# One 1024-wide subtraction for the low part of a tile of exponentials, in place of two 512-wide ones around a maximum

## The chip, the cores and the metric

One NeuronCore of a Trainium2 chip runs the whole kernel. The metric is device time in microseconds (us) of one execution, the median of several runs.

## The reference, cut to what matters

The input is a batch of 8 images of 512 channels and 32 x 32 = 1024 positions. Two layers follow each other, in fp32:

```
# layer 0, per image: 8 heads of 64 channels
xn   = group_norm(x)
q, k, v = split(qkv_w @ xn)              # per head 64 x 1024 each
attn = softmax(scale * q^T k)            # 1024 x 1024 per head
h    = attn applied to v                 # 64 x 1024 per head
y    = proj_w @ h + proj_b + x
# layer 1, per image: one head over all 512 channels
q = k = Wq @ y + bq
out = gamma * (softmax(q^T k) applied to (Wv @ y + bv)) + y
```

The change touches layer 0's head loop alone.

## The kernel before, in words

The kernel gets fp32 accuracy out of reduced-precision matmuls by splitting each operand into a high part (what the fp32r type keeps) and a low part (the fp32 value less the high part), and multiplying the parts that matter. The exponentials of the attention are split in the same way: ScalarE writes `eh`, the exponential rounded to fp32r, then writes the full exponential back in place into PSUM, and VectorE subtracts the two and writes the low part `el`.

**The loop.** Images run one after the other. In an image a prologue makes the values of all heads and the queries and keys of the first heads. Then comes the head loop: 8 heads (`h`) of 8 steps (`j`), tile number `i = 8 h + j`. A tile is 128 partitions by 1024 columns: two key tiles of 128 keys against one half (512) of the queries. The tile's scores fill both 512-column banks of a PSUM pair, `s0` for even and `s1` for odd steps. After the heads come the output projection and layer 1.

**What sets the order.** Each engine has its own program, written out by hand, and engines wait for each other by semaphores. Nothing reorders them. The function `image` of the tensor program and the function `image` of the vector program walk the same `h`, `j`.

**PSUM.** Four pairs of banks: `ps_s0`, `ps_s1` (scores), `ps_acc` (the attention applied to values), and `ps_misc`, whose two halves are separate buffers named `m0` and `m1`. `m0` takes the query/key projection of a later head, which is spread over steps (three matmuls a step, lines 1382 to 1384, four steps to one filling), and from the last step of head 5 on the first part of the output projection. `m1` takes the maxima: to subtract a row's maximum in the softmax the kernel makes the scores once more, transposed, with queries on the partitions (line 1434), and VectorE reduces them along the row (line 1104). Each step makes them for one tile of queries, seven tiles ahead (`MAX_AHEAD`), in two halves of 512 keys. Both halves go through the one bank `m1`: the second half's matmul must wait until VectorE has reduced the first half, and the next step's first half until VectorE has reduced the second. From the second step of head 7 on there are no maxima left.

A semaphore `filled[...]` counts fillings of a buffer, `drained[...]` counts its emptyings; `drained[s0]` and `drained[s1]` are raised by the last instruction that reads the tile of exponentials.

**TensorE's step** (13 matmuls of 512 columns where the step has a part of a query/key projection): the first maximum; the four score matmuls of the next tile (lines 1440, 1441; the first of them waits until the bank pair has been drained of the tile before last); the tile's high part applied to the values (two of line 1500), with the second maximum between the two; the previous tile's low part applied to the values (two of line 1540); three matmuls of a projection. Steps 0 and 4 have two more (lines 1549, 1551, a sum of exponentials that GpSimd made), and step 7 two of line 1488. Thus steps 0, 4 and 7 have 15 matmuls and the others 13. In head 7 line 1500's work is done by lines 1517 and 1518, two matmuls each time. These are TensorE's rows in the kernel before, from the projection's part of a head's step 3 to the low part in its step 4, with their waits; the change leaves them as they are. `w_v` stands for the third of the three buffers of queries and keys, which lie in that tile:

```order
L1382 MATMUL ps_misc<-xh,w_qk 128x512 [waits m0_drained]
L1383 MATMUL ps_misc<-xl,w_qk 128x512
L1384 MATMUL ps_misc<-xh,w_qk 128x512
L1434 MATMUL ps_misc<-k_hl,q_hh 128x512 [waits m1_drained]
L1440 MATMUL ps_s<-w_v 128x512 [waits s1_drained]
L1441 MATMUL ps_s<-w_v,k_h 128x512
L1440 MATMUL ps_s<-w_v 128x512
L1441 MATMUL ps_s<-w_v,k_h 128x512
L1500 MATMUL ps_acc<-eh,v_all 128x512 [waits e_hi,a_taken]
L1434 MATMUL ps_misc<-k_hl,q_hh 128x512 [waits m1_drained]
L1500 MATMUL ps_acc<-eh,v_all 128x512
L1540 MATMUL ps_acc<-el,v_all 66x512 [waits s1_drained]
```

Three waits on VectorE stand there: `m0_drained` (step 3, and step 7, in heads 0 to 5: a projection starts to refill the bank that VectorE has just read), `m1_drained` (each maximum) and `s0_drained` or `s1_drained` (each tile of scores).

**VectorE's step** reduces the first maximum (`row_max`, `only=0`); in steps 1 and 5 it makes the row maxima of four tiles (`full_max`, line 1111), which SyncE then sends on by a DMA; it subtracts bank 0's half of the tile (`head_exp_lo(h, j, 0)`, line 1159); in steps 3 and 7 it makes the low part of a finished query/key projection (`lo_qk`, line 1093) or, in every other step around head 6, adds a finished part of the output projection (`add_proj`, line 1170); it reduces the second maximum (`only=1`); it subtracts bank 1's half (`head_exp_lo(h, j, 1)`), which raises `drained[s0]` or `drained[s1]`. In step 2 a reciprocal of denominators follows (line 1179).

ScalarE's exponentials of a tile (lines 844 and 847) come ahead of VectorE's subtractions: `e_full` counts the full ones. GpSimd adds up tiles of `eh`.

Of the kernel before, what the change touches and what calls it, by code (L numbers as in the profile page):

```python
# [10 lines left out]
ST = N // P  # L11
# [10 lines left out]
F32 = mybir.dt.float32  # L22
F32R = mybir.dt.float32r
ALU = mybir.AluOpType
# [3 lines left out]
S = ("s0", "s1")  # L28
MISC = ("m0", "m1")
LAST = HEADS - 1  # L30
TILES = HEADS * ST + NH * ST
# [50 lines left out]
def unit_of(i):  # L82

    h, j = divmod(i, ST)
    if h + 2 < HEADS and j < 7:
        return ("qk", h + 2, 0, j + 1) if j < KT - 1 else ("qk", h + 2, 1, j - KT + 1)
    if h + 3 < HEADS:
        return ("qk", h + 3, 0, 0)
    if 0 <= i - PROJECT_FROM < 2 * len(PROJECT):
        return (*PROJECT[(i - PROJECT_FROM) // 2], (i - PROJECT_FROM) % 2)  # L90
# [6 lines left out]
def max_of(h, j):  # L97

    i = h * ST + j + MAX_AHEAD
    return divmod(i, ST) if i < HEADS * ST else None  # L100
# [116 lines left out]
def attention_kernel(nc, x, wqk, wv, wv1, wp, wq1, pb, norm_w, norm_b, bv1, bq1, gamma, group, out):  # L217
    with ExitStack() as ctx:
        def sb(name, shape, dt=F32):
            return ctx.enter_context(nc.sbuf_tensor(name, shape, dt))  # L220

        def sem(name):
            return ctx.enter_context(nc.semaphore(name))
# [31 lines left out]
        eh = [sb(f"eh{i}", [P, N], F32R) for i in range(2)]  # L255
        el = [sb(f"el{i}", [P, N], F32R) for i in range(2)]
# [25 lines left out]
        bank = {n: ctx.enter_context(nc.psum_tensor(f"ps_{n}", [P, N], F32)) for n in ("s0", "s1", "acc", "misc")}  # L282

        filled = {n: sem(f"{n}_filled") for n in USES}
        drained = {n: sem(f"{n}_drained") for n in USES}
# [16 lines left out]
        e_hi, e_full, hi_done, pv_done = sem("e_hi"), sem("e_full"), sem("hi_done"), sem("pv_done")  # L302
# [12 lines left out]
        def half(n):  # L315
            return slice(n * HALF, (n + 1) * HALF)

        def rows_of(h):
            return slice(D * (h % 2), D * (h % 2) + D)
# [36 lines left out]
        def tail_columns(i):  # L356

            n, piece = PIECES[i]
            return slice((1 - n) * HALF + piece.start, (1 - n) * HALF + piece.stop)

        def tail_queries(i):
            n, piece = PIECES[i]
            return slice(n * HALF + piece.start, n * HALF + piece.stop)
# [651 lines left out]
        def _(dve):  # L1015
            for n in drained:
                dve.sem_inc(drained[n], 1)
            for i in range(KT):
                c = slice(i * N, (i + 1) * N)
# [70 lines left out]
            def lo_qk(im, h, n):  # L1090
                s, c, ps = slot_of(h), half(n), misc(pair_of(("qk", h, n)))
                dve.wait_ge(qk_hi, im * HEADS * NH + h * NH + n + 1)
                drain(nc.vector.tensor_tensor(q_lm[s][:, c], ps, q_hh[s][:, c].bitcast(F32), ALU.subtract), ("qk", h, n))

            def row_max(im, h, t, only=None):
                for n, (pair, what) in enumerate(max_uses(h, t)):
                    if only not in (None, n):
                        continue
                    wait_filled(im, what)
                    if pair == "acc":  # L1100
                        ps = bank["acc"][:].rearrange("p (a n) -> p a n", a=NH)
                        drain(nc.vector.reduce_max(mx_half[h % 2][:, t, :], ps, AX_X), what)
                    else:
                        drain(nc.vector.reduce_max(mx_half[h % 2][:, t, n : n + 1], misc(pair), AX_X), what)  # L1104

            def full_max(im, h, n):
                for t in (n * QT + QT - 2, n * QT + QT - 1):
                    pair, what = max_uses(h, t)[-1]
                    dve.wait_ge(drained[pair], use(im, what, done=1))
                tiles = slice(n * QT, (n + 1) * QT)  # L1110
                nc.vector.reduce_max(mx[h % 2][:, tiles], mx_half[h % 2][:, tiles, :], AX_X).then_inc(max_ready, 1)
# [27 lines left out]
            def image(b, last):  # L1139
# [11 lines left out]
                        el[i % 2][:, 0:width], src, eh[i % 2][:, 0:width].bitcast(F32), ALU.subtract  # L1151
                    ).then_inc(emptied, 1)

                def head_exp_lo(h, j, a):
                    i, c = h * ST + j, half(a)
                    if a == 0:
                        dve.wait_ge(e_full, b * TILES + i + 1)
                        dve.wait_ge(pv_done, 1 + b * TILES + max(i - 1, 0))
                    low = nc.vector.tensor_tensor(el[i % 2][:, c], bank[S[j % 2]][:, c], eh[i % 2][:, c].bitcast(F32), ALU.subtract)  # L1159
                    if a:  # L1160
                        low.then_inc(drained[S[j % 2]], 1)

                def add_proj(m, n):
                    what = ("proj", m, n)
                    wait_filled(b, what)
                    if what == PROJECT[0]:
                        dve.wait_ge(mid_loaded, 16 * (b + 1) * KT)
                    x_part = x_mid[:, m, half(n)]
                    drain(
                        nc.vector.scalar_tensor_tensor(  # L1170
                            out=x_part, in0=misc("m0"), scalar=pb_c[:, m : m + 1], in1=x_part, op0=ALU.add, op1=ALU.add
                        ),
                        what,
                    )

                def invert_denominators(h):
                    for n in range(NH):
                        dve.wait_ge(den_spread[n], 16 * (b * LAST + h + 1))
                    nc.vector.reciprocal(rden_c[:], den_c[:]).then_inc(rden_ready, 1)

                def normalise_piece(i):
                    n, piece = PIECES[i]
                    r, c = rows_of(LAST), tail_columns(i)
                    ps = bank["acc"][:, half(n)]
                    if i == 0:

                        dve.wait_ge(add_lo, (b + 1) * UNITS)
                    if i == FIRST_PIECES:

                        dve.wait_ge(h_lo, (b + 1) * LAST)  # L1190
                    link(nc.vector.reciprocal(hf[r, c], ps[D:P, piece]))
                    nc.vector.tensor_tensor(hf[r, c], ps[0:D, piece], hf[r, c], ALU.mult).then_inc(
                        drained["acc"] if i == len(PIECES) - 1 else tail_scaled, 1
                    )

                for h in range(HEADS):
                    for j in range(ST):
                        maximum = max_of(h, j)
                        if maximum:
                            row_max(b, *maximum, only=0)  # L1200
                        if j == 1:
                            full_max(b, h, 1)
                        if j == 5 and h < LAST:
                            full_max(b, h + 1, 0)
                        head_exp_lo(h, j, 0)
                        work = unit_of(h * ST + j - 1)
                        if work and work[:4:3] == ("qk", KT - 1):
                            lo_qk(b, *work[1:3])
                        if work and work[:4:3] == ("proj", 1):
                            add_proj(*work[1:3])  # L1210
                        if maximum:
                            row_max(b, *maximum, only=1)
                        head_exp_lo(h, j, 1)
                        if h and j == 2:
                            invert_denominators(h - 1)
                        if h == LAST and j >= QT:
                            if j == QT:
                                dve.wait_ge(pv_done, 1 + b * TILES + LAST * ST + QT)
                            normalise_piece(j - QT)
# [28 lines left out]
                r, c, q = rows_of(LAST), tail_columns(len(PIECES) - 1), tail_queries(len(PIECES) - 1)  # L1248
# [102 lines left out]
            for b in range(B):  # L1351
                image(b, b == B - 1)
                if b + 1 < B:
                    prologue(b + 1, PROLOGUE)
# [426 lines left out]
```

## Time and profile before

| | |
|---|---|
| median of 3 runs | 2805.45 us (2802.34 to 2807.01) |
| the profiled execution, its own time | 2808.24 us |
| its span in the trace | 2806.2 us |
| TensorE busy | 2744.7 us, 98% of the span |
| weight loads busy | 2159.0 us, 77% |
| VectorE busy | 2172.9 us, 77% |
| ScalarE busy | 1705.3 us, 61% |
| GpSimd busy | 1447.9 us, 52% |
| granted TensorE clock, mean | 0.997 |

PE is TensorE, PEld its weight loads, DVE VectorE, ACT ScalarE, POOL GpSimd, SP SyncE. A matmul's recorded end is modelled and overlaps the next matmul, so the distance between the starts of matmuls tells more than their busy time. In the timeline each row has the start in us from the span's start, the duration in us, the engine, the source line, and output<-inputs; in brackets, how long the engine had been idle before and who ended that.

### The profile page before, as it was taken

How to read it: one execution, taken by the hardware profiler on the slowest of the kernel's cores; microseconds unless marked ns; L12 is line 12 of the kernel's file. 1: busy time of each engine (PE TensorE's matmuls, PEld its weight loads, DVE VectorE, ACT ScalarE, POOL GpSimd, SP SyncE). 2: the span in 40 equal slices, each digit the busy share in tenths (PEclk: the TensorE clock that was granted, in tenths of full speed). 3: DMA queues.
4: the chain of work that ended last, by engine and by line, in shares of the span. 5: the costliest groups of instructions: out<-in, count | busy, mean ns of one | idle time of the engine just before them, and what ended most of it. 6: DMA issues, size and time to landing. Idle time of an engine off the chain costs nothing.

```text
span 2806.2 us, 35869 instructions
## 1 busy us (share of the span) xinstructions
PE 2744.7 (98%) x11600; PEld 2159.0 (77%) x11600; DVE 2172.9 (77%) x3454; ACT 1705.3 (61%) x2251; POOL 1447.9 (52%) x1143
## 2 busy tenths in 40 slices
PE   5999999999999999999999999999999999999997
PEld 4777887778877788777887778877788777877786
DVE  4788768887688877888768887688876887768875
ACT  3677437774377743776437864478644775458753
POOL 2687027870188602885038940388313882148811
PEclk9999999999999999999999999999999999999999
DMA  8353323533235322353124441254313443135420
GB/s 308 94 129 94 115 76 78 130 93 105 76 87 138 102 79 76 99 137 102 68 83 118 113 130 38 84 127 126 114 36 96 123 123 103 46 89 136 106 61 31
DMA packets 171354, 285.55 MB, mean 102 GB/s; under 512 B 71584, under 2 KB 71712, under 8 KB 167712
## 3 DMA queue, kind: packets, MB, share of 16 engines
q1 hardware_dynamic: 171168, 283.25, 36.7%
q8 instruction: 94, 1.54, 0.2%
q14 instruction: 92, 0.75, 0.1%
HBM read 135.08 MB, written 28.02 MB: 58 GB/s over the span
## 4 chain that ended last, share of the span: by engine, by line
PE 94%; DMA 2%; DVE 1%; ACT 1%; POOL 1%; issue 1%; SPq 1%; POOLq 0%; DVEq 0%; ACTq 0%
PE ps_s L1440 11%; PE ps_s L1441 9%; PE ps_misc L1434 8%; PE ps_acc L1540 7%; PE ps_acc L1500 7%; PE ps_misc L1382 6%; PE ps_misc L1384 6%; PE ps_misc L1383 6%; PE ps_s L1383 4%; PE ps_s L1382 4%; PE ps_s L1384 4%; PE ps_acc L1701 2%; PE ps_misc L1701 2%; PE ps_acc L1692 2%; PE ps_acc L1691 2%; PE ps_misc L1691 2%
## 5 line engine op out<-in xcount | busy, mean ns | idle before, releaser
L844 ACT ACTIVATE eh<-ps_s 128x1024 fp32r<-128x1024 f32 (+1 forms) x640 | 602.2, 941 | 473.3 <-PE ps_s L1441 466.0
L1104 DVE TENSOR_REDUCE mx_half<-ps_misc 128x1 f32<-128x512 f32 x992 | 681.0, 690 | 242.1 <-PE ps_misc L1434 212.2
L1159 DVE TENSOR_TENSOR el<-ps_s,eh 128x512 fp32r<-128x512 f32 x1024 | 694.3, 681 | 38.7 <-ACT ps_s L847 37.9
L847 ACT ACTIVATE ps_s<-ps_s 128x1024 f32<-128x1024 f32 (+1 forms) x640 | 599.2, 936 | 0.0
L721 POOL TENSOR_TENSOR e_add<-e_add,eh 128x512 f32<-128x512 f32 x336 | 433.5, 1290 | 84.9 <-ACT eh L844 67.1
L1440 PE MATMUL ps_s<-q_hh,k_hl 128*128 128x512 f32 x896 | 369.7, 413 | 10.7 <-DMA q_lm<-mx 7.6
L1441 PE MATMUL ps_s<-q_lm,k_h 65*128 65x512 f32 x896 | 356.5, 398 | 0.0
L1500 PE MATMUL ps_acc<-eh,v_all 128*128 128x512 f32 x896 | 355.0, 396 | 0.0
L721 POOL TENSOR_TENSOR hf<-hf,eh 128x512 f32<-128x512 f32 x224 | 289.1, 1291 | 17.6
L1434 PE MATMUL ps_misc<-k_hl,q_hh 128*128 128x512 f32 x736 | 289.5, 402 | 1.2 <-DVE mx_half L1104 1.2
L1540 PE MATMUL ps_acc<-el,v_all 128*66 128x512 f32 x896 | 279.6, 393 | 0.0
L1434 PEld LDWEIGHTS ps_misc<-k_hl,q_hh 128*128 128x128 f32 x736 | 224.6, 309 | 42.1 <-issue 4.3
L833 ACT ACTIVATE v_all<-ps_s 128x512 fp32r<-128x512 f32 x128 | 76.5, 598 | 295.8 <-PE ps_s L1384 295.8
L1382 PE MATMUL ps_misc<-xh,w_qk 128*128 128x512 f32 x576 | 233.3, 405 | 11.1 <-DVE xl L1069 9.4
L1383 PE MATMUL ps_misc<-xl,w_qk 128*128 128x512 f32 x576 | 227.6, 395 | 0.0
L1384 PE MATMUL ps_misc<-xh,w_qk 128*128 128x512 f32 x576 | 227.5, 395 | 0.0
L1440 PEld LDWEIGHTS ps_s<-q_hh,k_hl 128*128 128x128 f32 x896 | 169.4, 189 | 74.7 <-DVE el L1159 18.7
L691 POOL TENSOR_TENSOR gm<-gm 128x4 f32<-128x4 f32 x8 | 8.1, 1019 | 423.8 <-DVE gm L1057 423.8
L803 POOL TENSOR_TENSOR x_mid<-hl_f,x_mid 128x512 f32<-128x512 f32 x32 | 54.2, 1707 | 303.0 <-DVE hl_f L1282 303.0
L718 POOL TENSOR_TENSOR e_add<-eh 128x512 f32<-128x512 f32 x56 | 72.4, 1292 | 261.3 <-ACT eh L844 258.2
L1383 PE MATMUL ps_s<-w_v,xh 128*128 128x512 f32 x512 | 200.4, 391 | 0.0
L1382 PE MATMUL ps_s<-w_v,xh 128*128 128x512 f32 x512 | 200.3, 391 | 0.0
(175 smaller groups left out, 5643.0 us busy)
## 6 DMA issues: line engine op xcount, KB each, us to landing
w_qk<-qk_hl SPq DMA_DIRECT2D x70, 512.0 KB, 4.5
w_v<-v_hl SPq DMA_DIRECT2D x22, 1024.0 KB, 5.6
x_in<-in_x SPq DMA_DIRECT2D x8, 2048.0 KB, 8.5
x_mid<-in_x SPq DMA_DIRECT2D x32, 512.0 KB, 4.0
out<-x_mid SPq DMA_DIRECT2D x16, 1024.0 KB, 4.4
ha_other<-ha SPq DMA_DIRECT2D x112, 128.0 KB, 3.3
ha<-rden_row SPq DMA_DIRECT2D x112, 128.0 KB, 3.2
k_hl<-q_hh SPq DMA_DIRECT2D x96, 128.0 KB, 2.3
```

The lines of the kernel that those rows point to most:

```text
L721: added(nc.gpsimd.tensor_tensor(total, total, e[:, half(a)].bitcast(F32), ALU.add))
L844: nc.scalar.activation(eh[i % 2][:, 0:width], src, ACT.Exp, scale=scale).then_inc(e_hi, 1)
L847: nc.scalar.activation(src, src, ACT.Exp, scale=scale).then_inc(e_full, 1)
L1104: drain(nc.vector.reduce_max(mx_half[h % 2][:, t, n : n + 1], misc(pair), AX_X), what)
L1159: low = nc.vector.tensor_tensor(el[i % 2][:, c], bank[S[j % 2]][:, c], eh[i % 2][:, c].bitcast(F32), ALU.subtract)
L1382: nc.tensor.matmul(ps, w_high, m_high, start=start, stop=False)
L1383: nc.tensor.matmul(ps, w_high, m_low, start=False, stop=False)
L1384: return nc.tensor.matmul(ps, w_low, m_high, start=False, stop=stop)
L1434: last = nc.tensor.matmul(ps, q_hh[s][:, queries], k_hl[s][:, half(n)], start=True, stop=True)
L1440: nc.tensor.matmul(ps, k_hl[s][:, keys], q_hh[s][:, half(n)], start=True, stop=False)
L1441: return nc.tensor.matmul(ps, k_h1[h % 2][0 : D + 1, keys], q_lm[s][0 : D + 1, half(n)], start=False, stop=True)
L1500: last = nc.tensor.matmul(a_bank, head_high_v(h, key), eh[i % 2][:, half(a)], start=t == 0 and a == 0, stop=t == QT - 1 and a == 1)
```

## The change

VectorE's two subtractions of a tile become one over both banks (128 x 1024), and it stands where the first of the two stood. So the low part of a projection, the addition of a projection's part and the second maximum now come behind the whole subtraction, and no instruction is left between the second maximum of a step and the first maximum of the next (but for the reciprocal in step 2). `drained[s0]` and `drained[s1]` are raised ahead of the second maximum. Nothing else moves; other engines' programs and all DMAs are the same. VectorE has 512 instructions fewer (8 images x 64 tiles).

```diff
-                def head_exp_lo(h, j, a):
-                    i, c = h * ST + j, half(a)
-                    if a == 0:
-                        dve.wait_ge(e_full, b * TILES + i + 1)
-                        dve.wait_ge(pv_done, 1 + b * TILES + max(i - 1, 0))
-                    low = nc.vector.tensor_tensor(el[i % 2][:, c], bank[S[j % 2]][:, c], eh[i % 2][:, c].bitcast(F32), ALU.subtract)
-                    if a:
-                        low.then_inc(drained[S[j % 2]], 1)
+                def head_exp_lo(h, j):
+                    i = h * ST + j
+                    dve.wait_ge(e_full, b * TILES + i + 1)
+                    dve.wait_ge(pv_done, 1 + b * TILES + max(i - 1, 0))
+                    nc.vector.tensor_tensor(el[i % 2][:], bank[S[j % 2]][:], eh[i % 2][:].bitcast(F32), ALU.subtract).then_inc(
+                        drained[S[j % 2]], 1
+                    )
...
-                        head_exp_lo(h, j, 0)
+                        head_exp_lo(h, j)
                         work = unit_of(h * ST + j - 1)
                         if work and work[:4:3] == ("qk", KT - 1):
                             lo_qk(b, *work[1:3])
...
                             add_proj(*work[1:3])
                         if maximum:
                             row_max(b, *maximum, only=1)
-                        head_exp_lo(h, j, 1)
```

VectorE's order in steps 2 and 3 of a head (the reciprocal ends step 2). Before:

```order
L1104 TENSOR_REDUCE mx_half<-ps_misc 128x1 [waits m1_filled]
L1159 TENSOR_TENSOR el<-ps_s,eh 128x512 [waits pv_done,e_full]
L1104 TENSOR_REDUCE mx_half<-ps_misc 128x1 [waits m1_filled]
L1159 TENSOR_TENSOR el<-ps_s,eh 128x512
L1179 RECIPROCAL rden_c<-den_c 128x8 [waits den_spread1,den_spread0]
L1104 TENSOR_REDUCE mx_half<-ps_misc 128x1 [waits m1_filled]
L1159 TENSOR_TENSOR el<-ps_s,eh 128x512 [waits pv_done,e_full]
L1093 TENSOR_TENSOR q_lm<-ps_misc,q_hh 128x512 [waits qk_hi]
L1104 TENSOR_REDUCE mx_half<-ps_misc 128x1 [waits m1_filled]
L1159 TENSOR_TENSOR el<-ps_s,eh 128x512
```

With the change, the same two steps and the first maximum of step 4 (the last row's second instruction; lines behind the edit are one less, `x2` is two instructions in a row that read alike):

```order
L1158 TENSOR_TENSOR el<-ps_s,eh 128x1024 [waits pv_done,e_full]
L1104 TENSOR_REDUCE mx_half<-ps_misc 128x1 [waits m1_filled]
L1178 RECIPROCAL rden_c<-den_c 128x8 [waits den_spread1,den_spread0]
L1104 TENSOR_REDUCE mx_half<-ps_misc 128x1 [waits m1_filled]
L1158 TENSOR_TENSOR el<-ps_s,eh 128x1024 [waits pv_done,e_full]
L1093 TENSOR_TENSOR q_lm<-ps_misc,q_hh 128x512 [waits qk_hi]
L1104 TENSOR_REDUCE mx_half<-ps_misc 128x1 [waits m1_filled] x2
```

The projection's low part (line 1093) and the second maximum have moved behind the whole subtraction, and two maxima now stand side by side.

VectorE's order in step 1 of head 6, where a part of the output projection is added, and the first instructions of step 2. Before:

```order
L1104 TENSOR_REDUCE mx_half<-ps_misc 128x1 [waits m1_filled]
L1111 TENSOR_REDUCE mx<-mx_half 128x4 [waits m1_drained]
L1159 TENSOR_TENSOR el<-ps_s,eh 128x512 [waits pv_done,e_full]
L1170 SCALAR_TENSOR_TENSOR x_mid<-ps_misc,cols,x_mid 128x512 [waits mid_loaded,m0_filled]
L1104 TENSOR_REDUCE mx_half<-ps_misc 128x1 [waits m1_filled]
L1159 TENSOR_TENSOR el<-ps_s,eh 128x512
L1104 TENSOR_REDUCE mx_half<-ps_misc 128x1 [waits m1_filled]
L1159 TENSOR_TENSOR el<-ps_s,eh 128x512 [waits pv_done,e_full]
```

With the change, from the subtraction of step 1 to the end of step 2:

```order
L1158 TENSOR_TENSOR el<-ps_s,eh 128x1024 [waits pv_done,e_full]
L1169 SCALAR_TENSOR_TENSOR x_mid<-ps_misc,cols,x_mid 128x512 [waits mid_loaded,m0_filled]
L1104 TENSOR_REDUCE mx_half<-ps_misc 128x1 [waits m1_filled] x2
L1158 TENSOR_TENSOR el<-ps_s,eh 128x1024 [waits pv_done,e_full]
L1104 TENSOR_REDUCE mx_half<-ps_misc 128x1 [waits m1_filled]
L1178 RECIPROCAL rden_c<-den_c 128x8 [waits den_spread1,den_spread0]
```

Here the addition (line 1170, now 1169) and the second maximum have moved behind the second half of the subtraction.

## Rows read from the trace of the kernel before

**Rows 1.** The page: busy time and share of the span.
```profile
PE 2744.7 (98%) x11600; PEld 2159.0 (77%) x11600; DVE 2172.9 (77%) x3454; ACT 1705.3 (61%) x2251; POOL 1447.9 (52%) x1143
```

**Rows 2.** Waits of the weight loads: who waited for whom, us, times, longest.
```profile
PEld ps_s L1440 <- DVE el L1159: 23.3, 82, 0.5
...
PEld ps_misc L1382 <- DVE q_lm L1093: 10.7, 32, 0.4
...
PEld ps_misc L1434 <- DVE mx_half L1104: 0.2, 1, 0.2
```

**Rows 3.** Groups of VectorE instructions: busy us, mean ns, idle before and releaser.
```profile
L1159 DVE TENSOR_TENSOR el<-ps_s,eh 128x512 fp32r<-128x512 f32 x1024 | 694.3, 681 | 38.7 <-ACT ps_s L847 37.9
L1104 DVE TENSOR_REDUCE mx_half<-ps_misc 128x1 f32<-128x512 f32 x992 | 681.0, 690 | 242.1 <-PE ps_misc L1434 212.2
```

**Rows 4.** Timeline, TensorE: one instruction of step 0 in heads 1, 2, 6, 7.
```profile
799.68 0.39 PE L1549 MATMUL ps_acc<-e_high,block 128*66 128x512 f32 x1
825.81 0.39 PE L1549 MATMUL ps_acc<-e_high,block 128*66 128x512 f32 x1
...
930.61 0.39 PE L1549 MATMUL ps_acc<-e_high,block 128*66 128x512 f32 x1
...
958.27 0.39 PE L1549 MATMUL ps_acc<-e_high,block 128*66 128x512 f32 x1
```

**Rows 5.** Timeline, TensorE, head 1: first maximum of steps 5 and 6.
```profile
813.21 0.39 PE L1434 MATMUL ps_misc<-w_v 128*128 128x512 f32 x1
...
816.22 0.40 PE L1434 MATMUL ps_misc<-w_v 128*128 128x512 f32 x1
```

**Rows 6.** Timeline, head 1, step 3 and the start of step 4.
```profile
806.28 0.40 PE L1434 MATMUL ps_misc<-w_v 128*128 128x512 f32 x1
...
806.71 0.69 DVE L1104 TENSOR_REDUCE mx_half<-ps_misc 128x1 f32<-128x512 f32 x1 [0.22 <-PE ps_misc L1434]
...
807.32 0.68 DVE L1159 TENSOR_TENSOR el<-ps_s,eh 128x512 fp32r<-128x512 f32 x1
...
807.92 0.68 DVE L1093 TENSOR_TENSOR q_lm<-ps_misc,q_hh 128x512 fp32r<-128x512 f32 x1
...
808.52 0.68 DVE L1104 TENSOR_REDUCE mx_half<-ps_misc 128x1 f32<-128x512 f32 x1
...
808.65 0.19 PEld L1382 LDWEIGHTS ps_misc<-xh,w_qk 128*128 128x128 f32 x1 [0.33 <-DVE q_lm L1093]
...
808.99 0.40 PE L1383 MATMUL ps_misc<-xl,w_qk 128*128 128x512 f32 x1
...
809.12 0.68 DVE L1159 TENSOR_TENSOR el<-ps_s,eh 128x512 fp32r<-128x512 f32 x1
...
809.85 0.19 PEld L1440 LDWEIGHTS ps_s<-q_hh,k_hl 128*128 128x128 f32 x1 [0.29 <-DVE el L1159]
```

**Rows 7.** Timeline, VectorE: a 1024-wide reduction and the next instruction, without a wait.
```profile
1005.58 1.21 DVE L1102 TENSOR_REDUCE mx_half<-ps_acc 128x2 f32<-128x1024 f32 x1
1006.71 0.68 DVE L1104 TENSOR_REDUCE mx_half<-ps_misc 128x1 f32<-128x512 f32 x1
```

**Rows 8.** Timeline, head 0, steps 0 and 1: a first maximum that waited.
```profile
772.85 0.68 DVE L1104 TENSOR_REDUCE mx_half<-ps_misc 128x1 f32<-128x512 f32 x1
...
773.64 0.31 PEld L1434 LDWEIGHTS ps_misc<-k_hl,q_hh 128*128 128x128 f32 x1 [0.56 <-issue]
...
774.30 0.69 DVE L1104 TENSOR_REDUCE mx_half<-ps_misc 128x1 f32<-128x512 f32 x1 [0.17 <-PE ps_misc L1434]
```

**Rows 9.** Timeline, VectorE: step 1 of head 6.
```profile
932.11 0.15 DVE L1111 TENSOR_REDUCE mx<-mx_half 128x4 fp32r<-128x8 f32 x1
932.18 0.68 DVE L1159 TENSOR_TENSOR el<-ps_s,eh 128x512 fp32r<-128x512 f32 x1
932.78 0.74 DVE L1170 SCALAR_TENSOR_TENSOR x_mid<-ps_misc,cols,x_mid 128x512 f32<-128x512 f32 x1
933.44 0.68 DVE L1104 TENSOR_REDUCE mx_half<-ps_misc 128x1 f32<-128x512 f32 x1
```

## The prediction

> **What bounds the kernel now.** I read the page's busy shares first [rows 1]: TensorE has 98% of the span, VectorE 77%, and 98% says only that matmuls overlap. The second view, the waits of the weight loads [rows 2], shows where TensorE still loses time in the head loop: 23.3 us waiting for the low part of the exponentials (line 1159, which drains a pair of score banks), 10.7 us for a projection's low part (line 1093), and 0.2 us for a maximum. Third, the groups of VectorE [rows 3]: it sits idle 242.1 us before the maxima, nearly all of it waiting for TensorE, and 38.7 us before its subtractions. So VectorE isn't the limit by its sum of work; TensorE waits for it by the order of the work inside a step.
>
> The size of that loss comes from the timeline. Between the same matmul of heads 1 and 2 lie 825.81 - 799.68 = 26.13 us [rows 4]. A step of 13 matmuls that waits for nothing takes 816.22 - 813.21 = 3.01 us [rows 5], 0.231 a matmul, and one of 15 takes 3.47. A head is five of the one and three of the other, 25.46 us, so **a head loses 0.67 us now**. Between heads 6 and 7 lie 958.27 - 930.61 = 27.66 us [rows 4], with two matmuls more (0.46): a loss of 1.74 us, since there the output projection's additions come into VectorE's order.
>
> Rows 6 show one losing step. The first maximum's matmul starts at 806.28 and VectorE's reduction of it at 806.71, 0.43 later; four VectorE instructions follow at 0.60 us each. The projection's low part ends at 807.92 + 0.68 = 808.60, the load that waits for it starts at 808.65, and the next matmul at 808.99; less one pitch, the waiting matmul went at 808.76, **0.16 after VectorE's end**. Then the second bank's subtraction ends at 809.80 and TensorE's score matmul waits for it, too.
>
> **The change, part by part.** Removed: 512 VectorE instructions, and every wait of the scores, since the bank pair is drained ahead of the second maximum. That gives back at most the present loss, 0.67 us a head and 1.74 in head 6.
>
> The wide operation. No row of before shows a subtraction of 1024 columns. The nearest is a 1024-wide reduction out of PSUM, after which the next instruction starts 1006.71 - 1005.58 = 1.13 us later [rows 7]. Bounds: two halves as now, 1.20 [rows 6]; 1.07, if the fixed part of 0.07 went altogether. I take 1.13: the 512-wide reduction and the 512-wide subtraction both take 0.60 to the next instruction [rows 6], so the 1024-wide ones should agree.
>
> What now comes behind it. I count in us from the start of a step's first-maximum matmul. VectorE starts the reduction at 0.43, the subtraction at 1.03, and is free at 2.16. A second maximum then ends at 2.16 + 0.69 = 2.85 [its length: rows 3]. The matmul of the next step's first maximum wants the same half bank, and behind that maximum VectorE no longer has half a subtraction to do while it waits. How long TensorE takes to answer there is the **second unknown**. From below 0.16, as above; from above 0.34: in head 0 a reduction ended at 772.85 + 0.68 = 773.53, and the answering maximum's reduction started at 774.30, 0.43 of which is matmul and hand-over [rows 8]. That matmul waits for a second thing as well, so 0.34 is the end of the range. The load for a maximum takes 0.31 against 0.19 for the projection's [rows 8, 6], so I take 0.16 + 0.12 = 0.28, an estimate from these rows.
>
> Loss in each step of heads 0 to 5:
> - Steps 2 and 6: 2.85 + 0.28 = 3.13 against 3.01: 0.12 each.
> - Steps 1 and 5 have the row maxima of four tiles besides, which put the next instruction off by 0.07 [rows 9]: 0.19 each.
> - Steps 0 and 4 have 15 matmuls; 3.13 lies inside 3.47: nothing.
> - Step 3: the projection's low part starts at 2.16 and ends at 2.84; its bank's next matmul could go at 3.00, but has only 10 matmuls ahead of it (2.31). That is 0.69 late. The second maximum follows at 2.76, ends at 3.45 and is answered at 3.73, against 3.01: 0.72. The later one counts.
> - Step 7, with 15 matmuls: 3.73 against 3.47: 0.26.
>
> Sum 2 x 0.12 + 2 x 0.19 + 0.72 + 0.26 = 1.60; less 0.67, **0.93 us more a head**.
>
> Head 6 adds a projection's part in steps 1, 3, 5 and 7, which occupies VectorE for 0.66 where the low part took 0.60 [rows 9]. Steps 1 and 5: 2.16 + 0.07 + 0.66 + 0.69 + 0.28 = 3.86, a loss of 0.85 each; step 3: 0.78; step 7: 0.32; steps 2 and 6: 0.12 each. Sum 3.04; less 1.74, 1.30 more. Head 7 has no maximum after its first step, so I cost it at nothing: its additions have only the subtraction ahead of them, and no maximum behind.
>
> The sum: 6 x 0.93 + 1.30 = 6.88 us an image, x 8 = **55 us**. The profiled execution took 2808.2 us, 2.8 above the median of the runs; 2808.2 + 55 - 2.8 = **2860.4 us**.
>
> What I cost at nothing: the row maxima go to SyncE from the same place ahead of the subtraction, no DMA is moved, and the scores that need them come two steps later; the reciprocal in step 2 lies in VectorE's wait for the next maximum. ScalarE and GpSimd get more time per step.
>
> A rule speaks against the change. The Trainium skill, Perfetto Trace Analysis, section Optimizing Tensor Performance, has independent matmul groups rotate through different PSUM banks, so that emptying one overlaps the next group. The maxima use one half bank, and the trace agrees that the emptying then lies in the path where it waits: 0.77 from the end of one reduction to the start of the next [rows 8]. By that rule the maxima's terms above stand; without them only the projections' would, 2831 (first rival).
>
> **Rivals.**
> - *Only the projections' bank is waited for* (TensorE answers a maximum in 0.16). Losses: steps 1 and 5, 0.07 each; step 3, 0.69; step 7, 0.22: 1.05, less 0.67 is 0.38; head 6 2.65 less 1.74 is 0.91. (6 x 0.38 + 0.91) x 8 = 26: 2831 us. For it: 0.2 us in all of waiting for maxima now [rows 2]. Against: that has the cover of half a subtraction, which goes.
> - *The engine splits the wide subtraction* and it is worth no less than 1.20: 0.07 more in six steps, 0.42 x 7 x 8 = 24 more: 2884.
> - *Faster:* VectorE's saving is passed on. 0.07 a tile x 512 = 36 us, the waits for scores go, and the projection's and maxima's answers come in time: 2770. It decides at a subtraction of about 0.95 us, where the six losing steps shrink by 0.18 each and the sum meets the present loss. For it: TensorE's largest wait in this loop is that for the scores [rows 2]. Against: 1.13 [rows 7], and VectorE's 242 us of idling [rows 3], which a shorter sum of work only lengthens. The Trainium skill, VectorE: DVE Perf Modes, section on the TRN2 errata, says that a fixed cost is paid per instruction, so that one large tile pays it once; the trace agrees (0.07 saved), and by that rule alone fewer, wider operations would be faster.
> - *No change:* the subtraction comes near 0.95 us, and gains and losses meet.
>
> **How the numbers follow.** Forecast 0.75 (its own range 2840 to 2885), only the projections 0.12, split 0.05, faster 0.04, no change 0.04. A measurement of this kernel tells about 0.2% (5.6 us) from no change. Faster 0.04, same 0.04, slower 0.92. The range takes in the first rival with a narrower subtraction, 2825, and the answer of 0.34 (six steps x 0.06 x 56 heads = 20 more) with part of the split's 24: 2895.
>
> **What would show it.** Right: line 1158 near 1.21 us long, with 1.13 to the next start; no waits of loads for line 1158; waits of line 1432 for maxima (line 1104) and of line 1380 for line 1093 that were small before, the latter near 0.7 in every step 3; heads of about 27.06 us, and head 6 of 28.96. Wrong in part: waits at the projections alone. Wrong: a subtraction under 0.95 us, heads of 26.1 us or less, or the growth outside the head loop.

## The result, and the profile after

| | before | with the change |
|---|---|---|
| median, runs side by side | 2805.22 us (2802.34 to 2807.01, 4 runs) | 2864.91 us (2861.59 to 2865.86, 4 runs) |
| span of the profiled execution | 2806.2 us | 2863.8 us |
| VectorE instructions in the span | 3454 | 2942 |

The ratio is 1.0208, with a 95% interval of 1.0195 to 1.0221: slower by 59.7 us, where 55 was forecast. The granted TensorE clock was 0.997 in the profiled execution before and 0.996 with the change; a thousandth of the span is 3 us, so the clock does not explain the loss. The page's busy line shows what kind of a loss it is. VectorE works 67 us less than before [rows 1], and ScalarE and GpSimd as much as before:

```profile
PE 2766.2 (97%) x11600; PEld 2154.6 (75%) x11600; DVE 2106.0 (74%) x2942; ACT 1705.9 (60%) x2251; POOL 1447.7 (51%) x1143
```

The waits of the weight loads of the changed kernel (lines of TensorE are two less than before) answer to [rows 2]:

```profile
PEld ps_misc L1380 <- DVE q_lm L1093: 42.4, 64, 0.9
PEld ps_misc L1380 <- DVE x_mid L1169: 27.4, 32, 1.0
PEld ps_misc L1432 <- DVE mx_half L1104: 22.3, 125, 0.2
...
PEld ps_misc L1380 <- DVE w_v L1093: 21.2, 32, 0.9
```

The largest wait of before, 23.3 us for the low part of the exponentials, is gone. The waits for the bank of a projection (the first two rows and the last) have grown to 91.0 us, and those for the second maximum, which had been 0.2, to 22.3. Before, the bank's waits were 26.5 us: 10.7 [rows 2] and the two rows

```profile
PEld ps_misc L1382 <- DVE x_mid L1170: 10.4, 24, 0.5
...
PEld ps_misc L1382 <- DVE w_v L1093: 5.4, 16, 0.4
```

The number of times shows where they lie with the change: the 64 of `q_lm` and the 32 of `w_v` are the two projections of each of six heads in eight images, all of them (before, half of them), and the 32 of `x_mid` are the four additions of head 6.

VectorE's groups, answering to [rows 3], and VectorE's timeline in steps 5 to 7 of a head 0:

```profile
L1104 DVE TENSOR_REDUCE mx_half<-ps_misc 128x1 f32<-128x512 f32 x992 | 676.1, 685 | 357.2 <-PE ps_misc L1432 357.0
...
L1158 DVE TENSOR_TENSOR el<-ps_s,eh 128x1024 fp32r<-128x1024 f32 x512 | 622.2, 1215 | 42.1 <-ACT ps_s L847 41.3
```

```profile
802.20 0.69 DVE L1104 TENSOR_REDUCE mx_half<-ps_misc 128x1 f32<-128x512 f32 x1 [1.08 <-PE ps_misc L1432]
...
805.40 0.69 DVE L1104 TENSOR_REDUCE mx_half<-ps_misc 128x1 f32<-128x512 f32 x1 [0.71 <-PE ps_misc L1432]
806.01 1.21 DVE L1158 TENSOR_TENSOR el<-ps_s,eh 128x1024 fp32r<-128x1024 f32 x1
807.14 0.68 DVE L1104 TENSOR_REDUCE mx_half<-ps_misc 128x1 f32<-128x512 f32 x1
808.53 0.69 DVE L1104 TENSOR_REDUCE mx_half<-ps_misc 128x1 f32<-128x512 f32 x1 [0.71 <-PE ps_misc L1432]
809.14 1.22 DVE L1158 TENSOR_TENSOR el<-ps_s,eh 128x1024 fp32r<-128x1024 f32 x1
810.27 0.68 DVE L1093 TENSOR_TENSOR w_v<-ps_misc,w_v 128x512 fp32r<-128x512 f32 x1
810.87 0.68 DVE L1104 TENSOR_REDUCE mx_half<-ps_misc 128x1 f32<-128x512 f32 x1
812.27 0.69 DVE L1104 TENSOR_REDUCE mx_half<-ps_misc 128x1 f32<-128x512 f32 x1 [0.72 <-PE ps_misc L1432]
```

The reader should look at the brackets. From 805.40 on each first maximum finds VectorE idle for 0.71 us behind the second one: VectorE has nothing to do while its own reduction is answered by TensorE. VectorE's idle time before the maxima grew from 242.1 to 357.2 us: it works less, idles more, and by the waits above TensorE still waits for it longer. From 805.40 to 808.53 is a step of 13 matmuls, 3.13 us, and from 808.53 to 812.27 step 7, 3.74.

The heads, by the same matmul of step 0 in heads 1, 2, 6 and 7 as in [rows 4]:

```profile
814.87 0.39 PE L1547 MATMUL ps_acc<-e_high,block 128*66 128x512 f32 x1
...
842.01 0.40 PE L1547 MATMUL ps_acc<-e_high,block 128*66 128x512 f32 x1
```

```profile
950.43 0.39 PE L1547 MATMUL ps_acc<-e_high,block 128*66 128x512 f32 x1
...
979.40 0.39 PE L1547 MATMUL ps_acc<-e_high,block 128*66 128x512 f32 x1
```

A head takes 27.14 us in place of 26.13, head 6 takes 28.97 in place of 27.66. These are single heads. In the median of the eight images heads 1 to 5 take 27.11 us in place of 26.19 and head 6 28.98 in place of 27.68: 6 x 0.92 + 1.30 = 6.8 us an image, 55 us in eight. The growth is in the head loop: from the first score matmul of an image's head loop to that of its last tile the eight images take 57.5 us more, where the whole span grew by 57.6.

### The profile page after: what moved, and what is told of

The parts are those of the page before. It is cut to its first block, busy times and chain, and to the rows that moved or that the text cites. A ratio compares the mean times of both kernels' runs of the same rounds, so it can differ in the third digit from the quotient of the medians.

```text
span 2863.8 us, 35357 instructions
## 1 busy us (share of the span) xinstructions
PE 2766.2 (97%) x11600; PEld 2154.6 (75%) x11600; DVE 2106.0 (74%) x2942; ACT 1705.9 (60%) x2251; POOL 1447.7 (51%) x1143
## 4 chain that ended last, share of the span: by engine, by line
PE 86%; DVE 6%; DMA 3%; issue 2%; SPq 1%; ACT 1%; POOL 1%; POOLq 0%; DVEq 0%; ACTq 0%
PE ps_misc L1432 8%; PE ps_s L1438 8%; PE ps_s L1439 8%; PE ps_misc L1380 7%; PE ps_acc L1538 6%; PE ps_misc L1382 6%; PE ps_misc L1381 6%; PE ps_acc L1498 6%; PE ps_s L1381 4%; PE ps_s L1380 4%; PE ps_s L1382 4%; DVE el L1158 3%; PE ps_acc L1699 2%; PE ps_misc L1699 2%; PE ps_acc L1690 2%
## 5 line engine op out<-in xcount | busy, mean ns | idle before, releaser
L1104 DVE TENSOR_REDUCE mx_half<-ps_misc 128x1 f32<-128x512 f32 x992 | 676.1, 685 | 357.2 <-PE ps_misc L1432 357.0
L1158 DVE TENSOR_TENSOR el<-ps_s,eh 128x1024 fp32r<-128x1024 f32 x512 | 622.2, 1215 | 42.1 <-ACT ps_s L847 41.3
L1438 PE MATMUL ps_s<-q_hh,k_hl 128*128 128x512 f32 x896 | 357.9, 399 | 12.2 <-DMA q_lm<-mx 9.1
L1432 PE MATMUL ps_misc<-k_hl,q_hh 128*128 128x512 f32 x736 | 309.1, 429 | 4.9 <-DVE mx_half L1104 4.9
```

What stands on the lines that cost most here:

```text
L1158: nc.vector.tensor_tensor(el[i % 2][:], bank[S[j % 2]][:], eh[i % 2][:].bitcast(F32), ALU.subtract).then_inc(drained[S[j % 2]], 1)
L1432: last = nc.tensor.matmul(ps, q_hh[s][:, queries], k_hl[s][:, half(n)], start=True, stop=True)
L1438: nc.tensor.matmul(ps, k_hl[s][:, keys], q_hh[s][:, half(n)], start=True, stop=False)
```

## The experiments

Theory A is that of the prediction: the order of VectorE's work inside a step, with two waits that lose their cover, that for the second maximum and that for a projection's bank. Rival B: the wide operation over two banks costs in itself. Rival C: only the projection's bank is waited for. Ratios are to the kernel before, with their 95% intervals.

**Two halves, both early** (the changed kernel's order, no wide operation). Against the kernel before:

```diff
                         head_exp_lo(h, j, 0)
+                        head_exp_lo(h, j, 1)
...
                             row_max(b, *maximum, only=1)
-                        head_exp_lo(h, j, 1)
```

> Two 512-wide subtractions, both ahead of the second maximum: the changed kernel's order without its wide operation. Theory A (the order: no cover behind the second maximum, and the projection's bank drained later): 1.20 us in place of 1.13 in the six losing steps of a head, 0.42 us a head, 56 heads, 24 us more than the changed kernel: 2889 us (2880 to 2900). Rival B (the wide operation over two banks is itself what costs): back to 2805 us. Rival C (only the projection's bank): 0.07 more in steps 3 and 7, 8 us more: 2873 us.

Measured: 2884.97 us, ratio 1.0283 (1.0269 to 1.0297). Rival B falls: without the wide operation the kernel is slower still. The same two kinds of waits stand in the trace, each larger (line 1434 is the maximum, 1382 the projection):

```profile
PEld ps_misc L1434 <- DVE mx_half L1104: 47.9, 208, 0.3
PEld ps_misc L1382 <- DVE q_lm L1093: 46.7, 64, 1.0
PEld ps_misc L1382 <- DVE x_mid L1170: 29.5, 32, 1.1
PEld ps_misc L1382 <- DVE w_v L1093: 23.2, 32, 1.0
```

The wide operation by itself is worth 2885.0 - 2864.9 = 20 us; the order costs 2885.0 - 2805.9 = 79.

**The projection's low part first.** Against the changed kernel:

```diff
-                        head_exp_lo(h, j)
                         work = unit_of(h * ST + j - 1)
                         if work and work[:4:3] == ("qk", KT - 1):
                             lo_qk(b, *work[1:3])
                         if work and work[:4:3] == ("proj", 1):
                             add_proj(*work[1:3])
+                        head_exp_lo(h, j)
```

> The changed kernel with the projection's low part (and the addition of a projection's part) ahead of the wide subtraction. Theory A: the projection's bank is drained at 1.71 us, in time, but the second maximum of steps 3 and 7 still ends at 3.45 and is answered at 3.73, so a step loses what it lost: 2865 us (2857 to 2868); the waits move from line 1093 and 1169 to line 1104. Rival C (only the projection's bank): 0.91 us a head and most of head 6's loss go, some 60 us: 2800 to 2810 us.

Measured: 2862.39 us, ratio 1.0204 (1.0189 to 1.0220), the changed kernel's time within the intervals. All waits for the projection's bank by lines 1093 and 1169 are gone from the list, and one wait has taken them over:

```profile
PEld ps_misc L1432 <- DVE mx_half L1104: 95.7, 261, 0.9
```

So rival C falls, and a point of method comes with it: the 91.0 us of waits for a projection's bank in the changed kernel were real, yet taking them away gave back 2.5 us, which the intervals do not tell from nothing, because another wait of the same step ends as late: in the mean of heads 1 to 5 step 3 takes 3.74 us in both kernels, counted between the first score matmuls of two steps.

**The change in some steps only.** These three have the wide subtraction in the named steps and the old order in the others, by a cut that depends on the step (`HALF` is 512, `N` 1024; the second piece is left out where the cut is at `N`):

```diff
+def cut_of(j):
+    return N if j in (0, 4) else HALF
...
-                    i, c = h * ST + j, half(a)
+                    i, cut = h * ST + j, cut_of(j)
+                    c = slice(cut, N) if a else slice(0, cut)
```

Steps 0 and 4:

> The wide subtraction in steps 0 and 4 alone, where a step has 15 matmuls; the other steps as before. Theory A: the answered maximum at 3.13 us lies inside the step's 3.47, so nothing is lost, and the waits for scores of these steps go: 2800 to 2806 us. Rival B: a quarter of the tiles are wide, a quarter of the 60 us: 2820 us.

Steps 3 and 7:

> The wide subtraction in steps 3 and 7 alone. Theory A: steps 3 and 7 lose 0.72 and 0.26 us; of the present loss of 0.67 a head about 0.5 lies there; 0.5 us more a head and 0.5 in head 6, 28 us: 2833 us (2824 to 2842). Rival B: a quarter of 60 us: 2820 us. Rival C: nearly the whole 60 us: 2855 us or more.

Steps 1, 2, 5 and 6:

> The wide subtraction in steps 1, 2, 5 and 6 alone, where no projection's bank is waited for in heads 0 to 5. Theory A (the second maximum without cover): 0.19 us in steps 1 and 5 and 0.12 in 2 and 6, less about 0.2 of the present loss, 0.4 a head, and 0.8 in head 6: 26 us, 2831 us (2822 to 2842). Rival B (the wide operation itself): half the tiles, 30 us: 2835 us. Rival C (only the projection's bank): head 6 alone, 6 us less what the scores' waits give back: 2800 to 2812 us.

Measured: 2808.53 us, ratio 1.0011 (1.0002 to 1.0020); 2834.64 us, 1.0104 (1.0090 to 1.0118); 2830.89 us, 1.0088 (1.0074 to 1.0102). Against the medians of before that were run beside them (2805.92 and 2805.72) that is 2.6 + 28.7 + 25.2 = 56.5 us, where the whole change cost 59.7. The loss is one of steps, and nearly adds up. Two 15-matmul steps take the wide operation almost for nothing; by rival B each group would have paid by its number of tiles. In the kernel with steps 1, 2, 5 and 6 the wait for the maximum is there without the growth at the projections of heads 0 to 5:

```profile
PEld ps_misc L1441 <- DVE mx_half L1108: 22.9, 128, 0.2
...
PEld ps_misc L1389 <- DVE q_lm L1097: 11.5, 32, 0.4
```

The first of the three missed its expectation (2800 to 2806) by 2.5 us, and steps 0 and 4 should have lost nothing; the other two came within 2 us of theirs.

**Not in the first tile.** What was left out is seen in an image's first step. VectorE's rows with the change, head 0, steps 0 and 1:

```profile
786.06 1.22 DVE L1158 TENSOR_TENSOR el<-ps_s,eh 128x1024 fp32r<-128x1024 f32 x1 [0.33 <-ACT ps_s L847]
787.20 0.68 DVE L1104 TENSOR_REDUCE mx_half<-ps_misc 128x1 f32<-128x512 f32 x1
788.65 0.69 DVE L1104 TENSOR_REDUCE mx_half<-ps_misc 128x1 f32<-128x512 f32 x1 [0.77 <-PE ps_misc L1432]
```

There the subtraction waits for ScalarE's first full exponentials, and now the second maximum waits behind all 1024 columns of it. Before, the subtraction waited as long, with 512 columns ahead of the second maximum ([rows 8] begin just behind this row):

```profile
772.24 0.69 DVE L1159 TENSOR_TENSOR el<-ps_s,eh 128x512 fp32r<-128x512 f32 x1 [0.33 <-ACT ps_s L847]
```

Two kernels leave the first tile of each image as before, one with all other tiles wide, one with those of steps 0 and 4:

```diff
+def cut_of(i):
+    return N if i else HALF
...
+    return N if i and i % QT == 0 else HALF
```

> The changed kernel with the first tile of each image cut in two as before. Theory A with a term that the sum had left out (in an image's first step the subtraction waits for ScalarE's full exponentials, and the second maximum now waits behind it): the step from the first to the second scores of head 0 takes 3.18 us again in place of 3.64; 0.46 x 8 = 3.7 us less than the changed kernel, 2861 us. Rival (that step's length has another cause, as the transfer of the row maxima): the step stays at 3.6, 2865 us.

> The wide subtraction in steps 0 and 4, but not in the first tile of an image. Theory A with that term: 3.7 us less than with the first tile: 2802 to 2806 us, no slower than before. Rival (the wide operation itself costs something in the 15-matmul steps): 2808 us, as with the first tile.

Measured: 2862.06 us, ratio 1.0197 (1.0183 to 1.0211), and 2805.43 us, ratio 0.9997 (0.9988 to 1.0005). Both medians fall by 3 us of the 3.7 expected. For the first the intervals with and without overlap, so the rows decide: from the first to the second scores of head 0, seven of the eight images take 3.64 us with the change and 3.18 in this kernel, as before; the first image, which has another prologue, did not grow. That is 0.46 x 7 = 3.2 us. In the image shown the first maximum of step 1 starts 788.34 - 786.28 = 2.06 us after the subtraction of step 0, against 788.65 - 786.06 = 2.59:

```profile
786.28 0.69 DVE L1166 TENSOR_TENSOR el<-ps_s,eh 128x512 fp32r<-128x512 f32 x1 [0.33 <-ACT ps_s L851]
786.88 0.68 DVE L1108 TENSOR_REDUCE mx_half<-ps_misc 128x1 f32<-128x512 f32 x1
787.48 0.68 DVE L1166 TENSOR_TENSOR el<-ps_s,eh 128x512 fp32r<-128x512 f32 x1
788.34 0.69 DVE L1108 TENSOR_REDUCE mx_half<-ps_misc 128x1 f32<-128x512 f32 x1 [0.18 <-PE ps_misc L1441]
```

The second kernel is level with before: apart from that tile, steps 0 and 4 lose nothing, as theory A has it.

**The wide subtraction last.** Against the changed kernel:

```diff
-                        head_exp_lo(h, j)
...
                             row_max(b, *maximum, only=1)
+                        head_exp_lo(h, j)
```

> The wide subtraction behind the second maximum. Theory A: the maximum has its cover back (1.13 us of it) and neither line 1104 nor line 1093 is waited for; but the scores' bank pair is drained late: the second maximum's reduction starts at 1.82 us, the subtraction at 2.42, its end at 3.63 is answered at 3.79, and the scores wanted to go at 3.24: 0.55 us lost in each of eight steps, 0.1 to 0.5 where a step has 15 matmuls: 2930 to 2970 us, with the waits on the subtraction. Rival B (the wide operation itself): as the changed kernel, 2865 us. Rival C: as before, 2805 us.

Measured: 2967.41 us, ratio 1.0572 (1.0556 to 1.0588). The wide operation with full cover behind the maximum is the slowest kernel of all, now by the scores' banks:

```profile
PEld ps_s L1438 <- DVE el L1158: 221.0, 399, 0.8
```

Thus each place of the subtraction has its own wait: ahead of the second maximum it holds up the maxima, behind it the scores. With half on either side, as before, both waits were small (0.2 and 23.3 us [rows 2]).

**Other cuts.** The kernel before with its cut at column 832, and at column 640, in all steps (`cut_of` returns that number):

> The kernel before with its cut moved from column 512 to column 832: 832 columns ahead of the second maximum, 192 behind it. Theory A: the second maximum ends 0.20 us earlier than with all 1024 ahead, 2.65 us, and is answered at 2.93, inside 3.01; the scores' banks are drained at 2.9: only step 3 still loses (0.52) and step 7 (0.06): 0.58 us a head, 2.0 in head 6, against 0.67 and 1.74: 2803 us (2797 to 2815). Rival (the cost grows evenly with the columns that stand ahead of the second maximum): 5/8 of 60 us: 2843 us.

> The cut at column 640. Theory A: the first piece fills the time in which VectorE waits for the second maximum (its idle 0.15 to 0.2 us), the second piece ends 0.13 us earlier, and the scores no longer wait but in step 3 (0.43 us): 0.43 a head against 0.67, head 6 1.64 against 1.74: 12 us less, 2793 us (2791 to 2802), faster than both kernels. Rival (no order of these five operations is better than the present one): 2803 to 2810 us.

Measured: 2813.96 us, ratio 1.0029 (1.0018 to 1.0039), and 2801.58 us, ratio 0.9984 (0.9975 to 0.9993). With 832 of the 1024 columns ahead, the maxima are no longer waited for: the list has no row of line 1108, and with 192 columns (346 ns) left behind it the second maximum ends early enough. The rival, a cost that grows evenly with the columns, would have had 2843. The time lies in its range (2797 to 2815), but 8 us above before and 11 above the 2803 expected. Against before, the projections' waits have grown:

```profile
PEld ps_misc L1389 <- DVE q_lm L1097: 29.6, 64, 0.7
...
PEld ps_misc L1389 <- DVE x_mid L1177: 21.0, 32, 0.8
PEld ps_misc L1389 <- DVE w_v L1097: 14.6, 32, 0.7
```

65.2 us of them against 26.5 before (10.7 [rows 2], 10.4 and 5.4), for 23.3 us of waits for scores that are gone: 15 us more waiting, 8 us more time. That growth was foreseen: in the mean of heads 1 to 5 step 3 takes 3.54 us and step 7 3.53, which is 0.53 and 0.06 above 3.01 and 3.47, where 0.52 and 0.06 were expected. What was not foreseen is the rest: the expectation took every other loss of a head for gone, while heads 1 to 5 take 0.02 us more than before in the mean and not 0.09 less, and the first step of seven images grows here too, from 3.18 to 3.44. What makes the small losses that stay is not shown.

The cut at 640 is faster than both kernels, by 4 us against before (its interval excludes no change), at the upper end of its range (2791 to 2802) and a third of the 12 expected:

```profile
PEld ps_misc L1389 <- DVE q_lm L1097: 15.8, 32, 0.5
PEld ps_misc L1389 <- DVE x_mid L1177: 13.9, 24, 0.6
...
PEld ps_s L1447 <- DVE el L1166: 9.7, 63, 0.2
...
PEld ps_misc L1389 <- DVE w_v L1097: 7.8, 16, 0.5
```

The waits for scores fall from 23.3 to 9.7 us, 13.6 less, but those for the projections rise from 26.5 to 37.5, 11.0 more. The expectation had left 0.43 of the 0.67 us a head in step 3 and taken the other 0.24 for waits that a better cut takes away. Step 3 kept its loss: steps 3 and 4 together take 6.95 us in both kernels (mean of heads 1 to 5), 0.47 above 3.01 + 3.47, and the cut only moved that wait from one bank to another. The likely reason is that VectorE has five operations in a step of 13 matmuls, 5 x 0.60 = 3.0 us of work in 3.01. Of the rest about 0.1 us a head went. Whether a whole reordering of TensorE's program would free step 3 was not tried.

## Why the prediction was right

**The wide operation**: 1.13 us to the next start, from a reduction of the same width. Measured 807.14 - 806.01 = 1.13, and 1215 ns long where 1.21 was named. The Trainium skill, VectorE: DVE Perf Modes, section on the TRN2 errata, has (N + 151) / 0.96 ns for an fp32 `tensor_tensor` add, measured there at 512 and 2048 columns; as an estimate for this subtraction of 1024 columns that gives 1224. The trace agrees within 9 ns.

**The answer to a maximum**: taken as 0.28 between 0.16 and 0.34. In the rows above a second maximum ends at 807.14 + 0.68 = 807.82 and the next first maximum starts at 808.53: 0.71, less the 0.43 of matmul and hand-over, 0.28. The bounds were right to be apart, and choosing by the length of the weight load fits the rows:

```profile
807.87 0.31 PEld L1432 LDWEIGHTS ps_misc<-k_hl,q_hh 128*128 128x128 f32 x1
...
808.34 0.39 PE L1438 MATMUL ps_s<-q_hh,k_hl 128*128 128x512 f32 x1
```

The load that waits starts 0.05 behind VectorE's end here (807.87 against 807.82) and in [rows 6] (808.65 against 808.60), and takes 0.31 here and 0.19 there; the matmul behind this one starts at 808.34, and a pitch of 0.23 earlier is 808.11. No run changed a load alone. With 0.16 the time would have been the first rival's 2831.

**The steps**: 3.13 us for step 6, forecast 3.13; 805.40 - 802.20 = 3.20 for step 5, forecast 3.01 + 0.19; 3.74 for step 7, forecast 3.73. In step 3 of head 1:

```profile
822.10 0.69 DVE L1104 TENSOR_REDUCE mx_half<-ps_misc 128x1 f32<-128x512 f32 x1 [0.61 <-PE ps_misc L1432]
...
823.84 0.68 DVE L1093 TENSOR_TENSOR q_lm<-ps_misc,q_hh 128x512 fp32r<-128x512 f32 x1
...
824.58 0.19 PEld L1380 LDWEIGHTS ps_misc<-xh,w_qk 128*128 128x128 f32 x1 [0.90 <-DVE q_lm L1093]
...
824.92 0.40 PE L1381 MATMUL ps_misc<-xl,w_qk 128*128 128x512 f32 x1
...
825.86 0.69 DVE L1104 TENSOR_REDUCE mx_half<-ps_misc 128x1 f32<-128x512 f32 x1 [0.74 <-PE ps_misc L1432]
```

825.86 - 822.10 = 3.76 against 3.01 + 0.72 = 3.73. That the later of its two waits counts, and not their sum, is what the kernel with the low part first showed. The prediction named a wait near 0.7 for the projection in this step, and the list has up to 0.9: that is the load's wait, which begins ahead of its matmul's. The matmul itself went a pitch before 824.92, at 824.69, against 822.10 - 0.43 + 2.31 = 823.98 without a wait, 0.71 late where 0.69 was forecast.

**The heads**: 27.14 against 27.06, and head 6 28.97 against 28.96; in the median of the images 27.11 and 28.98. So the heads make the 55 us that were forecast.

**The term that was missing**: the step costed like the others although it isn't is the first of each image, where the subtraction waits for ScalarE. The row that could have told it, VectorE idle 38.7 us before its subtractions [rows 3], 0.33 of it in this step of one image, was read only as a sign of who waits. The term measures 3.2 us by the trace, and with the heads' 55 makes the 57.6 by which the span grew. The last 2 us up to 59.7 lie between the profiled executions and the medians, and runs of one kernel lie up to 5 us apart.

**The two rules**: the maxima take turns in one half bank, and once nothing stood between a reduction and the next matmul, the emptying lay in the path (0.71 us from the end of one reduction to the start of the next). That agrees with the Trainium skill, Perfetto Trace Analysis, section Optimizing Tensor Performance, which has independent matmul groups rotate through different PSUM banks. No run here gave the maxima a second bank, so what that is worth is not shown. The wide operation is worth 20 us by itself, 0.06 us in each of the six losing steps of seven heads in eight images, and the order that came with it costs 79. The Trainium skill, VectorE: DVE Perf Modes, section on the TRN2 errata, has a fixed cost that is paid per instruction. That agrees with these 20 us and did not make the kernel faster.

## What to carry to other kernels

Before merging two operations of an engine into one, look at what stands between them: here a reduction whose answer the second half covered, and merging the halves took the cover away, at four times what the merging saved. Where one buffer goes back and forth between two engines, count the round trip (here 0.71 us) and leave an operation behind the hand-over that fits into it. Of the sizes tried here, 0, 192, 384, 512 and 1024 columns behind the second maximum, 384 (546 ns) gave the shortest time, 2802 us, and both ends the longest, 2865 and 2967. And when a wait is found in a trace, look for the next one that ends nearly as late in the same step, since taking away the first alone gave back 2.5 of 59.7 us here.

## What the hardware showed that I had not expected

TensorE answered VectorE later by the kind of its weight load: 0.16 us for a load of 0.19, and 0.28 for the one of 0.31 that a maximum uses, whose weights the kernel reads at every fourth column. And 192 columns of subtraction, 346 ns, were enough behind the second maximum to make its wait vanish from the list.
